# Running sums laid out as rows for 128 heads: 128 fp32 transpositions against 128 bf16 products over three exact parts

### Which function is being tuned?

```python
dt = jnp.clip(jax.nn.softplus(dt + dt_bias), DT_MIN, DT_MAX)
A = -jnp.arange(1, H + 1)
dA = jnp.swapaxes(dtc, 2, 3) * A[None, None, :, None]
cs = jnp.cumsum(dA, axis=-1)                     # running sums, head x token
seg = cs[..., :, None] - cs[..., None, :]        # per head, token x token
Lmat = jnp.where(tri, jnp.exp(seg), 0.0)
scores = jnp.einsum('bclhn,bcshn->bchls', Cc, Bc) * Lmat
Ydiag = jnp.einsum('bchls,bcshp->bclhp', scores, xdt)
```

### What does the change do?

The running sums of the own 128 tokens (head x token, fp32) are split on VectorE into three bf16 parts whose sum is the fp32 value. Twelve DMAs, issued by GpSimd and each of 32 partitions by 128 bf16 values, put the parts of 32 heads below each other: `cs_lines` has 96 partitions (part, head within a block of 32) and four blocks. `pick` is three 32x32 identity matrices below each other. The tile of a head is then a product with K = 96: one column of `pick`, broadcast to 128 columns, against the block of `cs_lines`. The results land in the same places of banks 6 and 7. `cs_rest` and `cs_parts` lie in buffers that the quantisation uses later, so its first `sign` waits for the DMAs. On GpSimd the wait for the parts and the DMAs stand after the low parts of the tiles ahead of `("x", 2)` and before the low parts of `("x", 2)` and `("x", 3)`.

```diff
+CB, CPARTS = 32, 3
...
+        cs_rest = dtz[:, 0:P]
+        cs_parts = dta.bitcast(BF16)[:, 0:CPARTS * P].rearrange("p (i t) -> p i t", i=CPARTS)
+        cs_lines = sb("cs_lines", [CPARTS * CB, P // CB, P], BF16)
+        pick = sb("pick", [CPARTS * CB, CB], BF16)
...
             for k in range(1, first):
                 low(k)
             g.wait_ge(S.ones_set, 2)
+            g.wait_ge(S.cs_part, 2 * CPARTS - 1)
+            for i in range(CPARTS):
+                for b in range(P // CB):
+                    g.dma_start(cs_lines[CB * i:CB * (i + 1), b, :], cs_parts[CB * b:CB * (b + 1), i, :]).then_inc(S.cs_lined, 16)
             for q in range(HALVES + 1):
                 for k in split_beside(q):
                     low(k)
...
+            v.wait_ge(S.ident_in, 16)
+            for i in range(CPARTS):
+                rows = slice(CB * i, CB * (i + 1))
+                v.tensor_copy(pick[rows, :], ident[rows, rows]).then_inc(S.pick_set, 1)
...
+            def cs_split():
+
+                rest = cs[:, OWN]
+                for i in range(CPARTS):
+                    if i:
+                        v.wait_ge(S.cs_part, 2 * i - 1)
+                        v.tensor_tensor(cs_rest, rest, cs_parts[:, i - 1, :], ALU.subtract).then_inc(S.cs_part, 1)
+                        rest = cs_rest
+                        v.wait_ge(S.cs_part, 2 * i)
+                    else:
+                        v.wait_ge(S.dt_v, 5)
+                    v.tensor_copy(cs_parts[:, i, :], rest).then_inc(S.cs_part, 1)
...
                 if q < HALVES:
                     x_conv(q, 0)
                 if q == 0:
+                    cs_split()
                     dt_past()
                     bc_conv(0)
...
                 if i == 0:
                     a.wait_ge(S.thr_step, 2)
                     a.wait_ge(S.dt_v, 6)
+                    a.wait_ge(S.cs_lined, 16 * CPARTS * P // CB)
...
+                if j == 0:
+                    pe.wait_ge(S.pick_set, CPARTS)
+                    pe.wait_ge(S.cs_lined, 16 * CPARTS * P // CB)
                 for h in range(HPH):
-                    mm = pe.transpose(bank[6 + h // 4][:, P * (h % 4):P * (h % 4 + 1)],
-                                      cs_t[:, HPH * j + h:HPH * j + h + 1].broadcast_to([P, P]), ident)
+                    b, r = divmod(HPH * j + h, CB)
+                    mm = pe.matmul(bank[6 + h // 4][:, P * (h % 4):P * (h % 4 + 1)],
+                                   pick[:, r:r + 1].broadcast_to([CPARTS * CB, P]), cs_lines[:, b, :], start=True, stop=True)
                     if h % 4 == 3:
                         mm.then_inc(S.cs_mm, 1)
```

More of the change, by code:

```diff
@@ L207, in program @@
             ones_set dt_a dt_v dt_turned dt_t_done tap conv x_silu bc_tap bc_conv bc_silu cb_mm cb_done
-            cs_mm seg_done falls_done exp_done turn_mm xps_done xD_done m_done y_mm yoff_done y_inside y_sum yg_done
+            cs_part cs_lined pick_set cs_mm seg_done falls_done exp_done turn_mm xps_done xD_done m_done y_mm yoff_done y_inside y_sum yg_done
             g_silu squared ms_step grstd_done yn_done yT_mm yT_done abs_done thr_step total_mm
```

### Where does the old version spend its time?

How to read it: one execution, slowest core, us unless ns; L and a number is a source line. 1 busy time by engine, 2 the same in 40 slices (tenths; PEclk the granted TensorE clock), 3 DMA queues, 4 the chain that set the end, 5 groups by cost and what they waited for, 6 DMA issues and landing times.

```text
span 542.8 us, 8393 instructions; the slowest of 8 cores (530.1 to 542.8 us)
## 1 busy us (share of the span) xinstructions
PE 484.6 (89%) x3093; PEld 393.0 (72%) x3093; DVE 352.9 (65%) x654; ACT 322.8 (59%) x552; POOL 310.3 (57%) x157
## 2 busy tenths in 40 slices
PE   1987787899997796999999999999999999986993
PEld 1976663677774795998888888978898887634870
DVE  2779823324265478887997869777868687743443
ACT  1212120345354678989897888777877786524543
POOL 0845750545565306879997879678877783800000
PEclk9988989799999698999999999999999999998996
DMA  7585966299999427665457784775668543491000
GB/s 206 167 222 168 297 203 185 89 219 264 313 295 266 137 77 233 186 187 171 148 179 258 225 251 151 267 242 173 207 233 245 205 175 120 154 331 51 2 1 21
DMA packets 32265, 102.08 MB, mean 188 GB/s; under 512 B 3136, under 2 KB 3392, under 8 KB 32192
## 3 DMA queue, kind: packets, MB, share of 16 engines
q1 hardware_dynamic: 20928, 75.65, 41.7%
q10 hardware_dynamic: 11296, 25.89, 18.9%
HBM read 101.27 MB, written 0.26 MB: 187 GB/s over the span
## 4 chain that ended last, share of the span: by engine, by line
PE 62%; DMA 15%; DVE 12%; ACT 6%; issue 2%; POOL 2%; ACTq 0%; DVEq 0%; SPq 0%
PE bank L80 10%; PE bank L82 9%; PE bank L81 9%; PE bank L1190 9%; DMA stream<-w_D 6%; PE bank L1170 5%; DMA raw_ring<-w_A 4%; PE bank L1271 3%; PE bank L1016 3%; PE bank L1166 3%; PE bank L1142 2%; PE bank L1156 2%; PE bank L1090 2%; POOL w_lo L349 2%; DMA raw_ring<-w_x 2%
## 5 line engine op out<-in xcount | busy, mean ns | idle before, releaser
L349 POOL TENSOR_TENSOR w_lo<-raw_ring,w_hi 128x1024 fp32r<-128x1024 f32 (+1 forms) x97 | 238.2, 2471 | 155.1 <-DVE w_hi L413 94.3
L80 PE MATMUL bank<-x_turned_hi,w_hi 128*128 128x256 f32 x436 | 131.0, 301 | 7.9 <-DVE x_turned_lo L425 7.9
L81 PE MATMUL bank<-x_turned_lo,w_hi 128*128 128x256 f32 x436 | 127.5, 292 | 0.0
L82 PE MATMUL bank<-x_turned_hi,w_lo 128*128 128x256 f32 x436 | 127.1, 291 | 0.0
L80 PEld LDWEIGHTS bank<-x_turned_hi,w_hi 128*128 128x128 f32 x436 | 87.9, 201 | 13.9 <-DVE x_turned_lo L425 9.0
L562 DVE SCALAR_TENSOR_TENSOR x_conv_and_silu<-bank,par,x_conv_and_silu 128x255 f32<-128x255 f32 (+2 forms) x192 | 77.6, 474 | 24.4 <-ACT x_conv_and_silu L848 24.4
L81 PEld LDWEIGHTS bank<-x_turned_lo,w_hi 128*128 128x128 f32 x436 | 88.1, 202 | 1.2 <-issue 0.2
L82 PEld LDWEIGHTS bank<-x_turned_hi,w_lo 128*128 128x128 f32 x436 | 87.8, 201 | 0.0
L751 ACT ACTIVATE w_hi<-raw_ring 128x1024 fp32r<-128x1024 f32 x60 | 61.4, 1050 | 4.9 <-DMA raw_ring<-w_x 4.8
L1190 PE MATMUL bank<-whole_ring,y_turned 128*128 128x512 f32 x128 | 57.7, 594 | 2.1 <-DMA whole_ring<-w_out 1.3
L525 DVE SCALAR_TENSOR_TENSOR ternary<-stream,thr,above 128x1024 fp8e4<-128x1024 f32 x24 | 33.3, 1392 | 25.2 <-ACT above L785 25.2
(11 more groups left out here) (159 smaller groups left out, 919.8 us busy)
## 6 DMA issues: line engine op xcount, KB each, us to landing
stream<-w_D ACTq DMA_DIRECT2D x48, 512.0 KB, 6.7
raw_ring<-w_x SPq DMA_DIRECT2D x32, 512.0 KB, 4.7
raw_ring<-w_gate SPq DMA_DIRECT2D x32, 512.0 KB, 6.5
whole_ring<-w_out SPq DMA_DIRECT2D x32, 512.0 KB, 6.7
raw_ring<-w_B SPq DMA_DIRECT2D x17, 512.0 KB, 7.2
raw_ring<-w_A SPq DMA_DIRECT2D x15, 512.0 KB, 6.8
whole_ring<-w_bc SPq DMA_DIRECT2D x8, 512.0 KB, 6.1
whole_ring<-w_fuse SPq DMA_DIRECT2D x4, 512.0 KB, 9.2
```

Of the source, the lines that this page charges most:

```text
L80: pe.matmul(out, lh, rh, start=start, stop=False)
L81: pe.matmul(out, lh, rl, start=False, stop=False)
L82: return pe.matmul(out, ll, rh, start=False, stop=stop)
L349: g.tensor_tensor(split_tile(w_lo, *n), wtile(*n), f32(split_tile(w_hi, *n)), ALU.subtract)\
```

### How long did it take before?

| | |
|---|---|
| median of 3 runs | 543.93 us (542.56 to 548.43) |
| profiled execution | 544.64 us, span of its slowest core 542.8 us |
| spans of the 8 cores | 530.1 to 542.8 us |
| granted TensorE clock, mean | 0.958 on the slowest core |
| TensorE busy | 484.6 us, 89% of the span |
| weight loads of TensorE | 393.0 us, 72% |
| VectorE, ScalarE, GpSimd busy | 352.9 (65%), 322.8 (59%), 310.3 us (57%) |
| chain that ended last | PE 62%, DMA 15%, DVE 12%, ACT 6%, issue 2%, POOL 2% |
| `cs_rows`, L1142 | 128 instructions, 4.1% of the chain between 180 and 330 us |
| DMA | 102.08 MB, 188 GB/s; all issued from SyncE, ScalarE |

### What did the forecast say?

The prediction took TensorE, without idle time in the state-space layer, to bound the kernel. From 543.9 us it took 6.3 saved by cheaper products and added 9 lost by order on GpSimd: 547 us, range 539.5 to 555.

### Did it help?

Change in run time: +0.75%.

| | before | changed |
|---|---|---|
| median of 20 runs each | 544.17 us | 548.48 us |
| ratio | | 1.0075, 95% interval 1.0051 to 1.01 |
| profiled execution: spans of the cores | 530.1 to 542.8 us | 533.7 to 544.0 us |
| TensorE busy, slowest core | 484.6 us | 482.1 us |
| GpSimd busy, slowest core | 310.3 us | 315.6 us |

The kernel became 0.75% slower, about 4.1 us. Medians, here and further down, are of all runs, and a ratio leaves out the runs in which the cores of a die were longer at a lower granted clock than the others, or which lay over 1.5% above the fastest. One profiled execution differs by less (1.2 us between the slowest cores), since the cores reach the Mamba2 layer at different times, so distances are compared inside each core further down.

A forecast was written before the change was run, and what follows sets the result against it.

The forecast's parts named there:

- The saving per round: State-space layer, TensorE: eight fp32 transpositions at 109 ns become bf16 products at 59 ns, saving 0.4 us a round.
- What of it arrives: TensorE sets the pace in 15 or 16 rounds, so the cheaper products shorten the kernel by 6 to 6.5 us.
- The split on VectorE: VectorE gets five small 128x128 operations to split the running sums, about 1.3 us in all.
- One DMA issue on GpSimd: Each of twelve issues ahead of round 1's low parts was assumed to take 0.33 to 1 us, with 0.9 used.
- How the delay travels: Start of round 1: late low parts delay gate load, cast and ScalarE's activation, then VectorE; 9 us lost, nothing regained.
- other work first: VectorE, with other work before it needs the activation, falls only 12c - 1.8 us behind, c being one GpSimd issue.
- its formula: With c us per GpSimd DMA issue, ScalarE's activation comes at 202.6 + 12c us and VectorE falls 12c - 1.8 behind.
- The strongest way to the other side: GpSimd's issues as cheap as SyncE's 0.33 us: only 2 us lost at round 1, giving 540 us.

### Why was the prediction right, and where its terms were wrong?

**The cause.** The change made the kernel 0.75% slower (548.48 against 544.17 us) because at the start of the Mamba2 layer GpSimd makes the low weight parts that round 1 asks for first only after waiting for the running sums and issuing twelve DMAs. With those low parts put ahead of the wait, and all else kept, the first tile of differences of round 1 came 14.8 us after the scan that makes the running sums in place of 21.8 (12.9 before the change; mean of the cores), and the kernel took 542.07 us, 0.9967 of the kernel before. The full cost at the second round is 7.7 us; the cheaper products give 3.9 us back by round 16. With the cost alone (all of the change, but the fp32 transpositions put back) the lag of 7.3 us at the second round was still 7.3 us at round 16.

**The saving per round: right.** The forecast took 109 ns for an fp32 transposition and 59 ns for a bf16 product from a series of the last layer, 0.4 us for the eight of a round. The changed kernel's chain has 0.46 us for eight (57 ns each) where 0.87 stood. Its granted clock is 1.00 there. The Trainium skill, "TensorE: Matmul & The Clock Gate" (section "Wait — 56ns, not 53.3ns?"), gives 55.6 ns from start to start of back-to-back products of 128 columns at 2.4 GHz; the trace agrees within 2 ns.

**What of it arrives: forecast 6 to 6.5 us, measured 3.9.** This term was mis-sized. The forecast took TensorE as full in 15 or 16 rounds (each of some 16 us; they take 17.2, which changes nothing in the sum). Fourteen rounds, from round 2 to round 16, at 0.41 us are 5.7 us, but TensorE's idle time in them rose from 1.6 to 3.1 us (mean of the cores). It was full in the later rounds and not quite in the first ones: in the changed kernel's first 60 us behind round 2 it stood for 2.4 us (1.5 before). The rest is the clock: on the slowest core the granted clock fell to 0.52 for some 7 us after a stop of 1.78 us, and its rounds 2 to 16 took 240.8 us where those of the other seven took 238.0, which is 0.3 us in the mean of the eight. In the kernel before no core had less than 1.00 in these rounds. With the products alone changed (no split, no DMAs, running sums left out) the ratio was 0.9929, 3.9 us less than before; its four cores with a granted clock of 1.00 were 5.6 us ahead at round 16, 1.0 of them won by round 2, where the changed kernel wins nothing.

**The split on VectorE: right.** Estimated at 1.3 us for five small operations; they ran from 190.67 to 192.07 us, 1.4 us, before GpSimd could start. With the low parts put ahead of the wait VectorE was late by these 1.3 us, so they are most of the 1.9 us that were left there.

**One DMA issue on GpSimd: forecast 0.9 us, measured 0.50.** No row had it, and the forecast scaled SyncE's 0.33 us by how much slower GpSimd is on tiles. The group of these issues in the changed kernel (ns min, median, max) and their landing:

```profile
L364 POOL DMA_DIRECT2D cs_lines<-above x12: 496/498/725, 192.7 to 198.3; - x12
...
DMA to landing us min/median/max: 1.6/1.6/2.3
```

With three DMAs in place of twelve round 1 came 4.5 us earlier, again 0.50 us for each. The Trainium skill, "DMA: Bandwidth & Descriptors" (section "Anatomy of one DMA — SWDGE (gpsimd) path"), puts the fixed cost of a DMA issued from GpSimd at about 2.0 us, most of it at completion, and dispatch at some 50 ns. The landing of 1.6 us for 8 KB is near that. But in this trace GpSimd is held for 0.50 us by each, and where its next instruction is urgent this is the figure that counts.

**How the delay travels: the step that missed.** The forecast followed the delay to ScalarE's activation and had VectorE, which needs its result, fall behind by 12 issues less 1.8 us, as it "had other work first". With the 6.11 us that the twelve issues took, its formula puts the activation 19.0 us after the scan, and it came after 19.1. What released it was another thing, though: not the load and cast of the gate weights, which ended 1.07 us earlier (the load took 3.5 us, the forecast had 4.7), but TensorE's products. And VectorE fell behind by 8.7 us at the instruction that uses the result (24.4 us after the scan in place of 15.8 on the slowest cores; 8.9 us at the first tile of differences, mean of the cores), where the formula gives 4.3. Its other work was not done by then: the first of it moves a product to SBUF that TensorE makes only after the delayed products of round 1, so VectorE stood for 10.41 us and did its 4.4 us of other work (207.68 to 212.11 us) behind the delay and not during it. That is the whole difference.

**A term that the forecast had at nothing: the clock.** TensorE stood for 8.40 us and resumed at a granted clock of 0.50, and the 24 products of round 1's first tile took 5.3 us (201.33 to 206.59) where the kernel before, at 1.00, took 2.9 to 3.0. VectorE waited for what follows them, so an estimated 2.3 us of the 8.9 are this; no run separates it from the rest. The Trainium skill, "TensorE: Matmul & The Clock Gate" (section "What's actually happening"), has two states of this clock, 1.2 GHz when idle and 2.4 GHz when busy. The trace agrees, with 0.50 after the pause and 1.00 before it.

So the total, 547 against 548.48 us, is in part luck: it rests on sizes that balance, an issue of 0.9 us that was 0.50, a hand-on of 4.3 us by the measured issues that was 7.7 at round 2, and a saving of 6.3 us that was 3.9. With the issue put right and nothing else the same sum would have given 543.9 - 6.3 + 4.3 = 541.9 us, faster than before. The reason given for the direction, order on GpSimd against time saved on TensorE, stood up to every experiment.

**The strongest way to the other side**, issues as cheap as SyncE's with 540 us, did not come about, though the issue was nearer to SyncE's 0.33 us than to 0.9. Even with three DMAs in place of twelve the kernel took 543.96 us (ratio 1.0037, 0.999 to 1.0085): the wait for the sums still stood in the same place, and 4.4 us up to round 1 were still lost. That run leaves out the sums of 96 heads.

**Open.** Which of the engines stops TensorE in the first rounds when its products are shorter was not isolated: the profile shows no releaser for its longest stops there (1.78 us on core 7). From 231 to 300 us of the changed kernel VectorE is busy for 57.6 and ScalarE for 61.1 of 69 us.

### What carries over to other kernels?

When work that waits for a late value goes to an engine with a fixed order, look at what stands behind it in that order and who asks for it: here the low parts of the next weights, ready 6.5 us before they were needed (187.3 against 193.8 us), were turned into the critical path by a wait in front of them, and moving two low parts ahead of it took back 7 us up to the first tile of round 1. A delay must be followed through each engine's own order, not only through the data: an engine with "other work first" is idle too if that work waits for the delayed one. Such a pause of TensorE can cost its clock besides, and then the work behind it takes longer too. A saving read from one full window counts in full only in the rounds in which the engine is full.

### What did the runs show of the hardware?

- A plain DMA of 32 partitions by 256 bytes, issued from GpSimd, occupies it for 0.50 us (0.72 for the first), twelve in a row for 6.11 us, and lands 1.6 us after its issue.
- Fp32 transpositions of 128x128 follow each other at 109 ns, bf16 products of the same size with K = 96 and a weight column broadcast to 128 at 57 ns. Bf16 products of 128 columns without a broadcast take 59 ns here (48 in 2.84 us), so the broadcast, with a step of zero between the columns, costs the bf16 product nothing that can be seen.
- After the pause of 8.40 us at the start of round 1 the granted clock of TensorE was 0.50, and the stretch up to 207 us ran at 1.2 GHz: 24 products took 5.3 us in place of 2.9 to 3.0.
- After a stop of 1.78 us in later rounds the granted clock of one core was 0.52 from 275.5 to 282.4 us, and this core needed 240.8 us for rounds 2 to 16 where the other seven needed 238.0.
